# Fewer row units ahead of the columns, a sum copied one exponential later, and another order of the queries

## What was changed

Four things. The row units ahead of the columns are 14 and not 18: the values after the features have one unit each, not two, and the first two units come after the second feature, not the first. The later maxima lead by 5 units, not 6. ScalarE copies a finished sum after the fourth exponential of a quad, not after the third. A row unit takes 128 neighbouring queries, not every fourth one, and the turned maxima are written to neighbouring places.

```diff
-FIRST_LEAD, LEAD = 18, 6
+FIRST_LEAD, LEAD = 14, 5
...
                     for n in MAX_SLOT.get(k, ()):
                         put_max(n)
-                    if e == 2:
+                    if e == 3:
                         for n, (_, _, last) in enumerate(SUMS):
                             if last == g - 1:
                                 copy_sum(n)
...
-                        queries = slice(tile + QT * quarter, min(tile + QT * (quarter + 32), NQ), QT)
+                        queries = slice(tile * P + quarter, tile * P + quarter + 32)
...
-                        ins = nc.tensor.matmul(ps_col[at % CRING][0:MAX_PARTS, j::QT], max_part[:, p, side, j, :], ident_b[:, :],
+                        ins = nc.tensor.matmul(ps_col[at % CRING][0:MAX_PARTS, j * P:(j + 1) * P], max_part[:, p, side, j, :], ident_b[:, :],
...
             feature(FIRST_F)
-            rows(2)
             for f in range(FIRST_F + 1, FIRST_F + KC):
                 feature(f)
                 rows(2)
+            rows(2)
             for f in range(FIRST_F, FIRST_F + KC):
                 variance(f)
             for v in range(4, NV):
                 values(v)
-                rows(2)
+                rows(1)
 
             turn_max(0)
             rows(2)
```

## What the kernel has to compute

```python
qc = q - q.mean(axis=-1, keepdims=True)
kc = k - k.mean(axis=-1, keepdims=True)
cov = jnp.einsum('bhsd,bhtd->bhst', qc, kc) / D
q_var = jnp.var(q, axis=-1, ddof=1)
k_var = jnp.var(k, axis=-1, ddof=1)
scores = cov + q_var[..., :, None] * k_var[..., None, :] / D
attn = jax.nn.softmax(scores, axis=-1)
out = jnp.einsum('bhst,bhtd->bhsd', attn, v)
...
x = _layernorm(x + attention, axis=-1)
h = _silu(x @ w1.T * s1) * (x @ w2.T * s2)
h = gelu(h @ h1.T * s_h1); h = gelu(h @ h2.T * s_h2)
x = _layernorm(x + h @ w3.T * s3, axis=-1)
```

## Where the time went without the edit

| what | value |
|---|---|
| time, median of 3 runs (lowest to highest) | 345.2 us (344.5 to 346.25) |
| the profiled execution: time, span of the slowest core | 347.33 us, 345.5 us |
| TensorE matmuls busy | 318.1 us, 92% of the span |
| VectorE busy | 224.8 us, 65% |
| ScalarE busy | 218.1 us, 63% |
| from 140 to 160 us: TensorE, VectorE, ScalarE busy | 20.00, 17.69, 16.69 us |
| from 235 to 250 us: TensorE, VectorE, ScalarE busy | 13.47, 4.78, 10.78 us |

### Its profile

One profiled execution on the slowest core, in us unless ns is written; L12 is line 12 of the kernel. 1 busy time (PEld: TensorE's weight loads), 2 busy tenths in 40 slices (PEclk: granted clock), 3 DMA queues, 4 the chain that ended last, 5 costly groups with the idle time before them and its releaser, 6 DMA issues.

```text
span 345.5 us, 9122 instructions; the slowest of 8 cores (339.2 to 345.5 us)
## 1 busy us (share of the span) xinstructions
PE 318.1 (92%) x3957; PEld 190.9 (55%) x3957; DVE 224.8 (65%) x303; ACT 218.1 (63%) x405; POOL 92.9 (27%) x126
## 2 busy tenths in 40 slices
PE   2997998899989899999999999999879999999994
PEld 0345354344445445454554555745568888888884
DVE  3564888988898888888988898922426612112125
ACT  1575223777878787888888888999536643233253
POOL 4117438465345225443254333000000000000000
PEclk9999999999999999999999999999969999999999
DMA  7556273873640772606322140000000000000001
GB/s 187 188 189 165 73 261 90 200 226 106 160 155 2 203 222 76 233 9 197 117 69 76 46 124 2 4 4 2 4 2 2 1 0 2 0 0 0 3 0 61
DMA packets 14729, 29.90 MB, mean 87 GB/s; under 512 B 2819, under 2 KB 8531, under 8 KB 14687
## 3 DMA queue, kind: packets, MB, share of 16 engines
q1 hardware_dynamic: 10431, 16.61, 15.6%
q0 software_dynamic: 4256, 12.67, 13.4%
HBM read 24.32 MB, written 4.95 MB: 85 GB/s over the span
## 4 chain that ended last, share of the span: by engine, by line
PE 76%; DVE 8%; ACT 8%; DMA 4%; issue 3%; SPq 1%; ACTq 0%
PE ps_row L1052 21%; PE ps_sum L911 15%; PE ps_row L859 14%; PE ps_col L898 13%; DVE part_max L674 5%; ACT probs L576 4%; PE ps_col L810 3%; PE ps_col L835 2%; PE ps_col L884 2%; DMA x_in<-in_x_keys 2%; PE ps_col L1052 2%; DMA K<-k_rows 2%; DVE rest L659 1%; DMA q_rows<-stage 1%; ACT junk L596 1%
## 5 line engine op out<-in xcount | busy, mean ns | idle before, releaser
L674 DVE TENSOR_REDUCE part_max<-ps_row 128x2 f32<-128x1024 f32 x128 | 151.8, 1220 | 19.8 <-PE ps_row L859 17.3
L576 ACT ACTIVATE probs<-ps_col 128x512 f32<-128x512 f32 x256 | 136.8, 598 | 25.6 <-PE ps_col L898 23.3
L859 PE MATMUL ps_row<-K,Q 108*32 108x512 bf16 x1024 | 83.8, 380 | 6.3 <-DVE part_max L674 4.1
L898 PE MATMUL ps_col<-Q,K 108*32 108x512 bf16 x1024 | 88.6, 380 | 0.7 <-ACT probs L576 0.6
L911 PE MATMUL ps_sum<-probs,V 128*17 128x256 f32 (+1 forms) x928 | 83.5, 402 | 4.6 <-ACT probs L576 4.5
L1052 PE MATMUL ps_row<-hid,weights 128*128 128x512 f32 x256 | 59.9, 395 | 0.0
L1052 PEld LDWEIGHTS ps_row<-hid,weights 128*128 128x128 f32 x256 | 48.1, 188 | 11.6
L859 PEld LDWEIGHTS ps_row<-K,Q 108*32 108x32 bf16 x1024 | 32.6, 109 | 38.3 <-DVE part_max L674 11.4
L898 PEld LDWEIGHTS ps_col<-Q,K 108*32 108x32 bf16 x1024 | 32.1, 96 | 32.0 <-ACT probs L576 11.8
L770 DVE TENSOR_TENSOR hid<-raw,hid 128x512 fp32r<-128x512 f32 x24 | 16.5, 689 | 48.5 <-ACT hid L630 48.4
L911 PEld LDWEIGHTS ps_sum<-probs,V 128*17 128x17 f32 x928 | 28.8, 98 | 25.1 <-ACT acc L535 7.2
(11 more groups left out here) (105 smaller groups left out, 248.7 us busy)
## 6 DMA issues: line engine op xcount, KB each, us to landing
weights<-in_ffn_h POOLq DMA_DIRECT2D x16, 512.0 KB, 5.1
K<-k_rows SPq DMA_DIRECT2D x15, 216.0 KB
k_rows<-stage SPq DMA_DIRECT2D x8, 384.0 KB, 5.7
weights<-in_ffn_w POOLq DMA_DIRECT2D x6, 512.0 KB, 8.0
K<-k_rows SPq DMA_DIRECT2D x15, 144.0 KB
x_in<-in_x_keys SPq DMA_DIRECT2D x4, 512.0 KB, 7.7
K<-k_rows SPq DMA_DIRECT2D x17, 72.0 KB
q_rows<-stage SPq DMA_DIRECT2D x2, 384.0 KB, 3.2
```

The lines of the kernel that those rows point to most:

```text
L576: nc.scalar.activation(probs[g % 2][:, e, :], ps_col[RING_AT[("col", k)] % CRING][:, :], ACT.Exp).then_inc(exp_done, 1)
L674: nc.vector.reduce_max(dst, src, AX_X).then_inc(row_free, 1)
L859: ins = nc.tensor.matmul(ps_row[quarter:quarter + 32, at:at + BANK], Q[p % SLOTS][side][0:ROWS, queries], K[p % SLOTS][side][0:ROWS, c * B ...
L898: ins = nc.tensor.matmul(ps_col[at % CRING][quarter:quarter + 32, :], K[p % SLOTS][side][0:ROWS, tt * P + quarter:tt * P + quarter + 32], ...
```

## On the chip

Faster: a run takes 2.5% less time than it did.

The kernel now takes 336.37 us (median of 4 runs, 335.51 to 337.6), where it took 344.91 us in the same session: a ratio of 0.9746, with a 95% interval of 0.9716 to 0.9777.

The account below looks back on a forecast made before the run. The prediction took TensorE to carry the path where the change acts. About 2.2 us from the start and 4.5 from the copy made 6.7, less 2 for VectorE, giving 340.5 us, between 337.0 and 345.2.

Parts of the forecast that it names:

- The other query order: Row units and turned maxima: changed weight loads and strided writes lie beside the matmuls, so the new order was given nothing.
- The start: Before the first column: four fewer row units take at most 4.7 us from VectorE's reductions, leaving about 2.2 us.
- The payback: Among the columns: the four moved row units cost TensorE up to 4 x 0.63 = 2.5 us.
- The 2 us taken off for VectorE: Among the columns: four more reductions, 4.7 us, enter a stage VectorE nearly fills, holding TensorE more often; 2 us deducted.
- The way to the other side: Among the columns: VectorE sets the pace, 4.7 us return, waits for maxima drown the copies' gain; 347 us; slower given 0.09.
- the copy's size: Turns between sums: ten TensorE waits of 0.45 us for the fourth exponential, 4.5 us in all, most of which should go.

## Looking back

### Why the prediction was right in its direction and too small

The main cause of the gain is the place of the copy. With the copy behind the fourth exponential as the only edit, the kernel took 340.56 us beside 345.85 us, and the stage of the columns, from the first column to the last copy of a sum, shrank from 181.7 to 176.3 us: 5.4 of the 5.4 + 2.2 + 1.3 = 8.9 us that the three parts gave alone.

The mechanism was read rightly: ScalarE takes its instructions in the order of the program, and stood idle 0.51 us in front of the copy, which waited for TensorE's last sum, with a fourth exponential behind it whose column was already made. TensorE in turn waited for that exponential before the next sum. Put first, the exponential fills that time. The Trainium skill says so of the engine ("TensorE: Matmul & The Clock Gate", section "Architectural detail: the array is 16× 32×32, not 1× 128×128"): the queues of ScalarE and VectorE are strict FIFO. The trace agrees: the copy that waited 0.51 us kept the exponential until 89.19 us.

Its size was taken too small: 4.5 us, ten waits of 0.45 us before the sum's matmul. The idle time that a matmul shows starts at the modelled end of the matmul before it. The turn as a whole, from the third exponential to the next sum's matmul, was 2.33 us before and 1.75 with the copy alone, 0.58 us less, and the first interval between two copies agrees (12.64 to 12.07 us). Ten such turns are 5.8 us, about the 5.4 us that the stage lost. The idle time before the sum's weight load (PEld) had the size: 0.91 us in the same turn of the kernel before, as the row below shows, and 0.35 with the copy alone, 0.56 less.

```profile
89.89 0.16 PEld L911 LDWEIGHTS ps_sum<-probs,V 128*17 128x17 f32 x8 [0.91 <-ACT acc L535]
```

The step that failed is "The other query order changes weight loads and strided writes, which lie beside the matmuls; I give it nothing." Half of it holds: the row units' weight loads went from 107 to 95 ns, and with the order alone the interval between copies that has row units but no turn of the maxima took 12.09 us, 12.10 before. But the strided writes belong to matmuls that stand on TensorE's path. Writing to every fourth place, the 64 matmuls that turn the maxima took 314 ns each, and 218 to neighbouring places. The order of the queries alone shortened the columns by 2.2 us, though its device time, with an interval from 0.9921 to 1.0005 of the time before, can't show it. When the same 64 matmuls were added to the changed kernel, they made the columns 5.7 us longer with spread writes and 2.6 us longer with neighbouring ones.

The start was forecast at 2.2 us: 4.7 gained, 2.5 paid back. It gave 1.3 to 1.4. With the row units and the lead as the only edit, the front (from the first row unit to the first column) fell by 3.9 us and the columns grew by 2.6; with the two other parts in place it was 4.0 and 2.7. The gain was taken 0.7 us too high, at a whole reduction for each unit. But in the front VectorE also waits for row units: on core 3 for 1.7 us in all before its reductions there in the kernel before, and for 3.8 after, where one row unit and not two follows each of the values. That this wait makes the whole of the 0.7 us is not shown. The payback came out at the size of the forecast, which took it as TensorE's 0.63 us for each unit; the chain of waits mostly has 0.43 us for one, so the agreement may be luck.

The 2 us taken off for VectorE, on top of that payback, did not come. VectorE is fuller now (18.37 us of 20 between 140 and 160 us, 17.69 before) and does hold TensorE more often, as was said. From the first column to the last copy on core 1, before (total us, times, longest):

```profile
PEld ps_row L859 <- DVE part_max L674: 7.6, 12, 1.6
PE ps_row L859 <- DVE part_max L674: 2.5, 4, 1.1
```

and after:

```profile
PEld ps_row L859 <- DVE part_max L674: 9.9, 20, 1.0
PE ps_row L859 <- DVE part_max L674: 1.5, 4, 0.5
```

The waits are more but shorter, and whatever the four more reductions cost is within the 2.6 us. The way to the other side, a kernel paced by VectorE and waits for maxima, was not taken.

So 1.4 + 5.4 + 2.2 = 9.0 us stood against a forecast of 2.2 + 4.5 - 2 = 4.7. Of the 4.3 us between them the strided writes are 2.2, the deduction for VectorE 2 and the copy's size 0.9, and the start took 0.8 back. Front and columns together show 4.1 + 5.4 = 9.5, and the device time 8.5 with an interval of some 7.7 to 9.8 us (2.23% to 2.84% of 344.91). What stays open is why a moved row unit costs 2.6/4 = 0.65 us among the columns, more than the 0.43 us that TensorE's chain shows for one; the more frequent waits for VectorE may be the rest, but no run divides that.

### What to carry to other kernels

Where an engine works in order, look for an instruction that waits in front of one that is ready, and let the ready one go first; measure the worth by the distance between two fixed events on the path rather than by one engine's idle row. Work moved out of a front comes back in the stage that it enters, here 2.6 of 3.9 us, so forecast both. An access pattern is not free because the operation is small: ask whether its instruction stands alone on the busiest engine.

### What the runs showed of the hardware

A matmul of 128 columns with 2 columns of weights took 314 ns when it wrote to every fourth fp32 place of its PSUM bank, and 218 ns when it wrote to neighbouring places, with the same operands; 64 of them more cost the stage 0.09 us each in the first form and 0.04 us in the second. The Trainium skill states the rule ("SBUF — State Buffer", section "Door 1: The DMA port swizzle (why `[64,N]` ≈ `[32,N]`)"): PSUM has 8-byte cachelines, and a non-contiguous access pattern in PSUM slows matmuls significantly. These runs agree on the slowing, 314 ns against 218; the cachelines themselves no run here shows. A weight load of a row unit whose columns lie four apart took 107 ns and one of neighbouring columns 95, and this cost nothing here that could be measured: an interval with row units and no turn of the maxima stayed at 12.10 and 12.09 us.
